# Pair attention over 40 fields: the chunk transposes move from TensorE to VectorE, the scaling by Wl from VectorE to ScalarE

## What was changed

The rows of x are loaded in blocks, so that each run of 32 partitions holds 32 rows by 32 embedding elements (runs of 128 bytes in DRAM), four loads a chunk in place of two. One VectorE transpose in 32x32 blocks turns them straight into `xt`; TensorE's five transposes, their PSUM slot and ScalarE's copy are gone. The scaling by Wl is a ScalarE activation, behind the relus of step 8n-9 for chunk n (for chunk 1 behind step 2). The extension of chunk n stands behind the products of step 8n-2 in place of 8n-3. W1 is loaded in blocks and turned on VectorE as well, and the small loads are spread over two queues. Bookkeeping lines of the diff are left out.

```diff
@@ -44,15 +44,16 @@
     ROUND_DUOS = ROUND_STEPS * STEP_DUOS
     ROUNDS = STEPS // ROUND_STEPS
     CHUNKS_PER_ROUND = ROUND_STEPS // CHUNK_STEPS
-    TT = CHUNK_DUOS * FIELDS // P
-    U = FIELDS // TT
+    BLOCK = 32
+    BLOCKS = CHUNK_DUOS * FIELDS // BLOCK
     RING = 4
     INNER_RING = 16
     XT_RING = 3
     SLOTS = 3
     FIRST_DUOS = 4
-    WARM_UP = [12, 12]
+    FIRST_BLOCKS = FIRST_DUOS * FIELDS // BLOCK
+    WARM_UP = 24
     BANK = 512
     QUAD = 32
...
@@ -74,14 +75,16 @@
             return ctx.enter_context(nc.semaphore(name))
         ident = sb("ident", [P, P])
-        w1_rows = sb("w1_rows", [P, P])
-        w1_block = sb("w1_block", [P, P])
+        w1_rows = sb("w1_rows", [P, HIDDEN])
+        w1_turned = sb("w1_turned", [P, HIDDEN])
         w2_window = sb("w2_window", [P, 2 * QUAD - 1])
         wl_col = sb("wl_col", [P, 1])
         b1_col = sb("b1_col", [P, 1])
         b2_col = sb("b2_col", [P, 1])
         bl_col = sb("bl_col", [P, 1])
-        x_rows = [sb(f"x_rows{s}", [P, TT, 2, EMBED]) for s in range(2)]
+        x_rows = [sb(f"x_rows{s}", [P, CHUNK_DUOS * FIELDS]) for s in range(2)]
         xt = [sb(f"xt{s}", [P, CHUNK_DUOS * EXT]) for s in range(XT_RING)]
         inner = sb("inner", [P, INNER_RING * STEP])
         x_scaled = sb("x_scaled", [P, CHUNK_DUOS * FIELDS])
...
@@ -154,21 +159,21 @@
             return 2 + half + (2 * s if s < 2 else 3 * (s // 2) + 2)
-        TURN_AT = -13
+        TURN_AT = -6
+        SPREAD_AT = -2
+        SCALE_AT = -9
         GRAM_AT = -5
-        SPREAD_AT = -3
         gram_after = {max(n * CHUNK_STEPS + GRAM_AT, 1 + n): n for n in range(CHUNKS)}
-        turn_after = {max(n * CHUNK_STEPS + TURN_AT, 1): n for n in range(1, CHUNKS)}
-        spread_after = {max(n * CHUNK_STEPS + SPREAD_AT, 1 + n): n for n in range(1, CHUNKS)}
-        place = {("turn", 0): 0, ("weights", 0): 1}
+        turn_after = {n * CHUNK_STEPS + TURN_AT: n for n in range(1, CHUNKS)}
+        spread_after = {n * CHUNK_STEPS + SPREAD_AT: n for n in range(1, CHUNKS)}
+        scale_after = {max(n * CHUNK_STEPS + SCALE_AT, 1 + n): n for n in range(1, CHUNKS)}
+        place = {}
         for s in range(STEPS):
             place["layer", s, 0] = len(place)
             place["layer", s, 1] = len(place)
-            if s in turn_after:
-                place["turn", turn_after[s]] = len(place)
             if s in gram_after:
                 place["gram", gram_after[s]] = len(place)
...
@@ -185,17 +190,26 @@
         EXP_AT = [4, 5]
         SUMS_AT = [13, 14]
-        x_chunks = x.rearrange("(h c b) f e -> h c (b f e)", h=2, b=CHUNK_DUOS).rearrange(
-            "h c (p t e) -> h c p t e", p=P, t=TT)
+        x_chunks = x.rearrange("(h c b) f e -> h c (b f) e", h=2, b=CHUNK_DUOS)
         y_dram = y.rearrange("(a r k) o -> r a (k o)", a=2, k=ROUND_DUOS)
+        def rows_of(n, half, part, first, last):
+            at = half * EMBED + part * BLOCK
+            to = x_rows[n % 2][at:at + BLOCK, first * BLOCK:last * BLOCK].rearrange("r (c e) -> r c e", e=BLOCK)
+            of = x_chunks[half, n, first * BLOCK:last * BLOCK, part * BLOCK:(part + 1) * BLOCK]
+            return to, of.rearrange("(c r) e -> r c e", r=BLOCK)
         block = ctx.enter_context(nc.Block())
         @block.sync
         def _(sp):
-            def load_chunk(n):
+            def load_rows(n):
                 for half in range(2):
-                    sp.dma_start(x_rows[n % 2][:, :, half, :], x_chunks[half, n]).then_inc(x_loaded[n % 2], 16)
+                    for part in range(2):
+                        to, of = rows_of(n, half, part, 0, BLOCKS)
+                        sp.dma_start(to, of).then_inc(x_loaded[n % 2], 16)
             def store_gram(n):
                 sp.wait_ge(slots_emptied, count_to("gram", n))
...
@@ -222,25 +236,25 @@
                                  gram_dram[r, j].rearrange("h a k i n -> (h a k) (i n)")).then_inc(gram_loaded, 16)
             halves = [slice(half * HIDDEN, (half + 1) * HIDDEN) for half in range(2)]
-            sp.dma_start(x_rows[0][:, :, 0, :], x_chunks[0, 0]).then_inc(x_loaded[0], 16)
-            sp.wait_ge(zeroed, 1)
+            for half in range(2):
+                for part in range(2):
+                    to, of = rows_of(0, half, part, 0, FIRST_BLOCKS)
+                    sp.dma_start(to, of).then_inc(first_loaded, 16)
             for rows in halves:
-                sp.dma_start(w1_rows[rows, rows], w1).then_inc(w1_loaded, 16)
+                sp.dma_start(b1_col[rows, :], b1.rearrange("(h o) -> h o", o=1)).then_inc(b1_loaded, 16)
+            for part in range(2):
+                to, of = rows_of(0, 0, part, FIRST_BLOCKS, BLOCKS)
+                sp.dma_start(to, of).then_inc(x_loaded[0], 16)
             for rows in halves:
                 sp.dma_start(wl_col[rows, :], wl.rearrange("o e -> e o")).then_inc(wl_loaded, 16)
-            for rows in halves:
-                sp.dma_start(b1_col[rows, :], b1.rearrange("(h o) -> h o", o=1)).then_inc(b1_loaded, 16)
-            sp.wait_ge(zeroed, 2)
-            for rows in halves:
-                sp.dma_start(w2_window[rows, QUAD - 1:QUAD], w2.rearrange("o h -> h o")).then_inc(w2_loaded, 16)
-            load_chunk(1)
+            load_rows(1)
             for column, value in ((b2_col, b2), (bl_col, bl)):
                 sp.dma_start(column[:, :], value.rearrange("(h o) -> h o", o=1).to_broadcast([P, 1])).then_inc(
                     offsets_loaded, 16)
             for n in range(CHUNKS):
                 if n + 2 < CHUNKS:
-                    sp.wait_ge(slots_filled, count_to("turn", n))
-                    load_chunk(n + 2)
+                    sp.wait_ge(x_turned, n + 2)
+                    load_rows(n + 2)
                 store_gram(n)
                 if n % CHUNKS_PER_ROUND == CHUNKS_PER_ROUND - 1:
                     load_gram(n // CHUNKS_PER_ROUND)
...
@@ -261,14 +275,6 @@
             def wait_for_slot(*what):
                 if place[what] >= SLOTS:
                     pe.wait_ge(slots_emptied, place[what] - SLOTS + 1)
-            def turn_chunk(n):
-                pe.wait_ge(x_loaded[n % 2], 32 * (n // 2 + 1))
-                wait_for_slot("turn", n)
-                for t in range(TT):
-                    last = nc.tensor.transpose(banks_of("turn", n)[:, t * P:(t + 1) * P],
-                                               x_rows[n % 2][:, t, :, :].rearrange("p h e -> p (h e)"), ident[:, :])
-                last.then_inc(slots_filled, 1)
             def gram_matrix(n):
                 pe.wait_ge(scaled_ready, n + 1)
...
@@ -296,10 +302,9 @@
                         to = j * TILE + part * QUAD
                         for ab in range(2):
                             rows = slice(ab * EMBED, (ab + 1) * EMBED)
-                            of = ab * EMBED + part * QUAD
                             last = nc.tensor.matmul(
                                 banks[to:to + QUAD, ab * BANK:ab * BANK + HALF],
-                                w1_block[rows, of:of + QUAD], inner[rows, at:at + HALF], start=True, stop=True,
+                                w1_turned[rows, part * QUAD:(part + 1) * QUAD], inner[rows, at:at + HALF], start=True, stop=True,
                                 tile_position=(ab * TILE, to))
                 last.then_inc(slots_filled, 1)
...
@@ -329,12 +334,8 @@
                     nc.tensor.transpose(logit_bank[:, 0:P], ident[:, :], ident[:, :])
             pe.wait_ge(ident_ready, 2)
-            warm_up(WARM_UP[0])
-            turn_chunk(0)
-            pe.wait_ge(w1_loaded, 2 * 16)
-            nc.tensor.transpose(banks_of("weights", 0)[:, 0:P], w1_rows[:, :], ident[:, :]).then_inc(slots_filled, 1)
-            warm_up(WARM_UP[1])
-            pe.wait_ge(slots_emptied, count_to("weights", 0))
+            warm_up(WARM_UP)
+            pe.wait_ge(w1_ready, 1)
             for s in range(STEPS):
                 first_layer(s, 0)
...
@@ -364,17 +363,16 @@
         @block.scalar
         def _(act):
-            def copy_turned(n):
-                act.wait_ge(slots_filled, count_to("turn", n))
-                if n >= XT_RING:
-                    act.wait_ge(inner_ready, inner_to((n - XT_RING + 1) * CHUNK_STEPS - 1, 1))
-                    act.wait_ge(slots_filled, count_to("gram", n - XT_RING))
-                for first, last in (((0, FIRST_DUOS), (FIRST_DUOS, CHUNK_DUOS)) if n == 0 else ((0, CHUNK_DUOS),)):
-                    copied = nc.scalar.copy(
-                        window_view(xt[n % XT_RING], first * EXT, [[EXT, last - first], [TT, U], [1, TT]]),
-                        window_view(banks_of("turn", n), first * U, [[U, last - first], [1, U], [P, TT]]))
-                    copied.then_inc(slots_emptied if last == CHUNK_DUOS else first_turned, 1)
+            def scale_rows(n):
+                act.wait_ge(xt_ready, n + 2)
+                if n == 0:
+                    act.wait_ge(wl_loaded, 2 * 16)
+                else:
```

(83 more changed lines are left out.)

## The computation

```python
# x: (2048, 40, 64) float32; W1 (64, 64), b1 (64), W2 (1, 64), b2 (1), Wl (1, 64), bl (1)
ROW, COL = np.triu_indices(40, k=1)                # 780 pairs of fields
inner = x[:, ROW, :] * x[:, COL, :]
h = relu(einsum('bpe,he->bph', inner, W1) + b1)
logits = einsum('bph,oh->bpo', h, W2) + b2
attn = softmax(logits, axis=1)
pooled = sum(inner * attn, axis=1)
return pooled @ Wl.T + bl
```

## Baseline

| | before |
|---|---|
| measured, median of 3 | 1132.5 us (1132.02 to 1132.98) |
| profiled execution, span | 1130.7 us |
| PE (TensorE matmul) busy | 1119.2 us, 99% |
| DVE (VectorE) busy | 1008.4 us, 89% |
| ACT (ScalarE) busy | 982.5 us, 87% |
| DMA queues, largest share of 16 engines' span | 20.3% |
| mean granted TensorE clock | 0.997 |
| chain that ended last | PE 98%, DVE 1% |

### Profiler output for the unedited kernel

The page is one execution under the profiler, slowest core; times in us unless marked ns, Lnnn a source line. Parts: engine busy times, 40 slices in busy tenths (PEclk is TensorE's granted clock), DMA queues, the critical chain, the costliest instruction groups (busy, mean ns, idle before and its releaser), DMA issues.

```text
span 1130.7 us, 63330 instructions
## 1 busy us (share of the span) xinstructions
PE 1119.2 (99%) x29021; PEld 558.1 (49%) x29021; DVE 1008.4 (89%) x1169; ACT 982.5 (87%) x1220; POOL 0.7 (0%) x6
## 2 busy tenths in 40 slices
PE   9999999999999999999999999999999999999996
PEld 5544444446444444444454444444544444445453
DVE  8999979799797998979899797997979979799792
ACT  6888888888988989888888888889888888898885
POOL 0000000000000000000000000000000000000000
PEclk9999999999999999999999999999999999999998
DMA  3131221222212221222212213131131221212110
GB/s 76 25 68 30 63 41 27 66 41 55 39 30 63 42 57 35 48 47 40 64 29 52 47 34 70 25 68 35 29 70 30 63 41 26 68 35 58 29 18 31
DMA packets 220375, 51.32 MB, mean 45 GB/s; under 512 B 216016, under 2 KB 216016, under 8 KB 220112
## 3 DMA queue, kind: packets, MB, share of 16 engines
q1 hardware_dynamic: 219456, 47.11, 20.3%
q10 hardware_dynamic: 656, 0.16, 0.1%
HBM read 34.11 MB, written 13.12 MB: 42 GB/s over the span
## 4 chain that ended last, share of the span: by engine, by line
PE 98%; DVE 1%; ACT 0%; issue 0%; POOLq 0%; POOL 0%; DVEq 0%; ACTq 0%
PE slot L300 60%; PE logit_bank L320 30%; PE slot L282 4%; PE slot L269 4%; DVE inner L464 1%; PE logit_bank L329 0%; ACT hidden L391 0%; DVE weighted L529 0%; DVE row_max L515 0%; PE slot L356 0%; DVE x_scaled L452 0%; DVE stats L518 0%; DVE weighted L537 0%; DVE part L592 0%; PE slot L361 0%
## 5 line engine op out<-in xcount | busy, mean ns | idle before, releaser
L391 ACT ACTIVATE hidden<-slot,b_col 128x780 f32<-128x780 f32 x1024 | 876.0, 910 | 117.4 <-PE slot L300 116.7
L464 DVE TENSOR_TENSOR inner<-xt 128x1520 f32<-128x1520 f32 (+1 forms) x514 | 875.5, 1730 | 1.1
L300 PE MATMUL slot<-inner,w_block 64*32 64x390 f32 x16384 | 785.5, 488 | 0.3
L300 PEld LDWEIGHTS slot<-inner,w_block 64*32 64x32 f32 x16384 | 315.7, 107 | 331.6 <-issue 288.6
L320 PE MATMUL logit_bank<-hidden,w_window 64*32 64x390 f32 x8192 | 447.0, 487 | 0.6 <-ACT hidden L391 0.6
L320 PEld LDWEIGHTS logit_bank<-hidden,w_window 64*32 64x32 f32 x8192 | 159.0, 105 | 177.4 <-issue 83.7
L496 DVE COPY logits<-logit_bank 128x780 f32<-128x780 f32 x15 | 14.6, 971 | 83.8 <-PE logit_bank L320 83.8
L457 DVE TENSOR_TENSOR inner<-xt 128x80 f32<-128x80 f32 x256 | 60.1, 235 | 0.0
L374 ACT COPY xt<-slot 128x640 f32<-128x640 f32 (+1 forms) x65 | 44.5, 686 | 14.1 <-PE slot L269 14.1
L269 PEld LDWEIGHTS slot<-ident,x_rows 128*128 128x128 f32 x320 | 34.2, 141 | 40.2 <-issue 40.0
L282 PE MATMUL slot<-xt,x_scaled 64*40 64x40 f32 x4096 | 52.9, 205 | 0.0
(11 more groups left out here) (38 smaller groups left out, 35.3 us busy)
## 6 DMA issues: line engine op xcount, KB each, us to landing
x_rows<-in_r_x SPq DMA_DIRECT2D x127, 160.0 KB, 3.1
gram<-gram_dram SPq DMA_DIRECT2D x32, 400.0 KB, 3.8
gram_dram<-gram_rows SPq DMA_DIRECT2D x512, 12.5 KB
gram_dram<-gram_rows SPq DMA_DIRECT2D x256, 25.0 KB
x_rows<-in_r_x ACTq DMA_DIRECT2D x1, 160.0 KB, 3.4
w_rows<-in_L_rec_W SPq DMA_DIRECT2D x2, 16.0 KB, 2.5
wl_col<-in_L_rec_Wl SPq DMA_DIRECT2D x2, 0.2 KB, 2.3
b_col<-in_L_rec_b SPq DMA_DIRECT2D x2, 0.2 KB, 2.3
```

The costliest lines, as they stand in the source:

```text
L300: last = nc.tensor.matmul(banks[to:to + QUAD, ab * BANK:ab * BANK + HALF], w1_block[rows, of:of + QUAD], inner[rows, at:at + HALF], start= ...
L391: nc.scalar.activation(hidden[s % RING][:, half * PAIRS:(half + 1) * PAIRS].rearrange("p (a n) -> p a n", a=2), banks_of("layer", s, half) ...
L464: nc.vector.tensor_tensor(window_view(inner, to + half * HALF, [[PAIRS, duos], [SPAN, SHIFTS], [1, SPAN]]), window_view(fields, at + half ...
```

## Timing with the edit

The edit cost 3.7% of the run time.

The changed kernel takes 1174.2 us (1172.2 to 1176.4), against 1132.6 us for the kernel before in the same rounds: ratio 1.0367, 95% interval 1.0349 to 1.0384, slower by 41.6 us. Its profiled execution has a span of 1170.8 us.

A forecast was written before the change was run, and what follows sets the result against it. TensorE, busy for 99% of the span, was taken to set the time. +6 us at the start, 15 rounds x about +0.3 and +1 to 2 at the end made +12 us, 1144 us; 8 times in 10 between 1130 and 1168.

The forecast's parts named there:

- Slower, because the order of the waits costs what the transposes save: At each round's turn: 3.1 to 3.3 us of idle TensorE, as much as the round saves; slower given 0.83.
- About +0.3 us a round: Net loss in each of 15 rounds, from TensorE's idle time against the transposes taken off it.
- its two other terms: Per round: 3.1 us saved by taking transposes off TensorE, against 3.1 to 3.3 us of idle TensorE.
- The start loses 6 us net: Kernel start: extension of chunk 1 comes near 21.3, ScalarE wants it behind step 2, chunk 2 adds a wait; 6 us lost.
- +1 to 2 for the last stretch: End of the kernel: 1 to 2 us more, added beside the start and the 15 rounds.
- VectorE's transpose takes 0.7 to 0.75 us: Estimate from other VectorE rows for its new transpose of 640 columns, as it gives up 0.55 us of scaling.
- transposes run closer and the slots hide most of the wait, 1115 us: VectorE's transpose and products run closer than counted; half the saving stays, about 1115 us; any faster outcome given 0.13.
- the transpose takes 1.4 us, 1165 us: VectorE's transpose takes 1.4 us instead and the waits grow, to about 1165 us; no separate chance given.

## Afterwards

### Why the prediction was wrong in size and right in direction

The main cause of the slowdown is a new wait at each round's turn, with TensorE's half clock behind it. ScalarE's scaling needs an extension of VectorE that stands about eight steps further on, just where VectorE has stood still for the round's last scores. With the scaling alone put three steps later the kernel took 1096.5 us in place of 1174.2: 77.7 us were this wait, a second one at the start, and what hung on them. The rest of the change gains 36 us on 1132.6. With the extension alone put ahead of two steps' products it took 1097.0 us.

- **"Slower, because the order of the waits costs what the transposes save."** Right. The extension ended 18.5 us after the softmax began, as forecast, ScalarE waited 3.29 us and TensorE sat idle 3.09 us, against 3.1 to 3.3 forecast.
- **"About +0.3 us a round."** This step failed: it was 2.15 us, and over 15 rounds that is 28 us of the 30 us by which the forecast of 1144 us fell short. The sum held only the idle time and took the matmuls behind it at full speed. After 3.09 us of idle TensorE the granted clock was 0.57 for 4 us, and 16 first-layer matmuls took 1.56 us in place of 0.86. With 13 more matmuls in each of the 15 waits, which end before the wait does and whose results nobody uses, the kernel took 1151.2 us, 23.0 us less, and a round 70.14 us in place of 71.61: the half clock cost 1.47 us a round. The changed kernel itself shows the same: at the first of its 15 turns the clock stayed at 1.00, and that round took 70.38 us; the next 13 took 71.57 to 72.43.
- **The same step, its two other terms.** The saving per round was put at 3.1 us from the busy time of the transposes (0.77 us a chunk). Measured with the wait removed, a round took 66.74 us in place of 69.46, which saves 2.72. The 0.77 us were too much: in the kernel before the matmuls behind the five transposes start 0.70 us after these, so they held TensorE for 2.8 us a round. The wait alone costs 70.14 - 66.74 = 3.40 us, against 3.1 to 3.3. So of the 2.15 us the wait is 3.40, the clock 1.47, and the saving takes off 2.72; these are differences of the four measured distances, and add up to 2.15 by construction. Without the clock it would have been 0.7. By the forecast's own terms (3.1 to 3.3 less 3.1) it would have been 0 to 0.2, so that even its +0.3 was rounded up.
- **"The start loses 6 us net."** Near in size, 6.7 us, but in part by luck. The extension of chunk 1 came at 21.34 (forecast 21.3), and ScalarE waited 5.95 us, as reasoned. Behind TensorE's 5.22 us of idle time the matmuls ran slowly here too, which the forecast left out: 64 Gram matmuls took 1.30 us in place of 0.83 and the next 32 of the first layer 2.85 us in place of 1.54.
- **"+1 to 2 for the last stretch", beside the 15 rounds.** Right. It lost 3.3 us, but it holds the fifteenth wait; without one round's 2.15 us, 1.1 us are left.
- **"VectorE's transpose takes 0.7 to 0.75 us."** It takes 0.84 us for 640 columns, 0.76 from start to start; the extension still ended where the forecast had it, so the difference didn't matter. ScalarE's scaling takes 0.83 us in place of the copy's 0.69. The Trainium skill, "ScalarE: Activation LUTs", section "What ACT_TABLE_LOAD costs", adds about 93 ns to an ACTIVATE for each per-partition pointer operand; from its figures I estimate 186 + 0.833 x 640 + 93 = 812 ns, and the trace's 828 ns agrees.
- **The rival "transposes run closer and the slots hide most of the wait, 1115 us".** It didn't occur; the three slots hid almost nothing of the 3.29 us.
- **The rival "the transpose takes 1.4 us, 1165 us".** It didn't occur either, at 0.84 us. The measured time lies beyond this rival, for the other reason, the clock.

The Trainium skill, "TensorE: Matmul & The Clock Gate", section "What's actually happening", says that TensorE falls to 1.2 GHz when it has been idle and comes back when busy. The trace agrees at 14 of the 15 turns, with 0.57 behind 3.09 us of idle time and 1.00 before and after at the turn shown. At the first turn 3.18 us of idle time left the clock at 1.00, so the length of the idle time alone doesn't decide it; what does is open here.

### What to carry to other kernels

When work moves to another engine, follow not only its duration but the step at which its input is ready and the step at which the consumer comes to it, above all where an engine is held up by a periodic sync: here a constant of three steps was worth 77.7 us. A wait of the bounding engine costs its own length and, when it is about 3 us on TensorE, most often a slow stretch behind it: price both, here 3.40 and 1.47 us a round. If consumers need a result late (here the Gram matrix at step 8n-5), place the producer as late as they allow.

### What the runs showed of the hardware that was not expected

- Idle time of 3.02 to 3.12 us brought the clock down at 14 of 15 turns (0.57 over the next 4 us at the turn shown; 16 matmuls in 1.45 to 1.56 us at all 14), and 3.18 us at the first turn did not (1.00, 0.89 us). Matmuls in the gap whose results nobody uses kept the clock at 1.00 and gave back 23.0 us.
- A float32 matmul of 128 x 96 appears as two in the trace and took 0.23 to 0.24 us (22 in 5.15 us, 13 in 3.14 us); I had estimated about 0.14 us from the warm-up transposes.
- Loads in runs of 128 bytes in place of 256 (into which the old `x_rows` cut its rows) raised the packets from 220375 to 304567 and the main queue's share from 20.3% to 23.1%, and VectorE waited for them only 4.1 us in all, near the start.
